# Moving the first layer norm's work for six pairs, the first similarities, and two weight transfers in a fused decoder layer

## The chip, the cores and the metric

The kernel runs on one core of one Trainium2 chip. The metric is the time in device microseconds (us) of one execution; the median of three executions of the kernel before is 451.37 us (450.81 to 451.44). A core has five engines with a program of their own each: TensorE (PE: matmuls and transposes), VectorE (DVE), ScalarE (ACT), GpSimd (POOL) and SyncE (SP, which here only issues DMA transfers). The engines meet through semaphores: an instruction waits until a semaphore has reached a number, and raises one when it is done.

## The reference, cut to what matters

One post-norm decoder layer over 32 sequences of 56 tokens, width 128, in float32:

```
x = layernorm(x + self_attention(x))        # 16 heads, FAVOR+ features
x = layernorm(x + cross_attention(x, ctx))  # ctx: 32 x 1500 x 128
x = layernorm(x + mixture_of_experts(x))    # 8 experts, top 2
layernorm(x) = (x - mean) / sqrt(var + 1e-5)
```

In self attention each head's features are `exp(xw - max) * exp(-|x|^2 / 2) + 1e-6`. In cross attention the similarity of token i and context row j is a sum of a row term, a column term and a weighted product, and it goes through a softmax over j.

## The kernel before

The 32 sequences are worked as 16 pairs: a pair fills the 128 partitions with two sequences of 56 tokens padded to 64. The order on every engine is written out by hand, and each engine runs its list in that order.

**Start.** SP issues the transfers one after the other: `projT`, Wq, Wk, the turned x of pair 0, three weight matrices, the turned x of pairs 1 to 3, x itself with its padding (`res`), the rest of the turned x, then the context. ACT's queue brings `woT` and `bo_b`. PE first multiplies Wq and Wk into the projection (L918, the composite weights), then begins the pairs.

**Self attention** is a pipeline over pairs t. PE: q, k, v (L971), output projection of pair t-3 (L962), features (L980, two matmuls), numerators of pair t-2 (L947), turns of the features of t-1 (L929), key-value product of t-1 (L936), turn of the merged heads of t-2 (L956). DVE: residual and its statistics (L1309, L1311), norms (L1320), maxima (L1323, twice), merging heads (L1297, L1299, L1303), offsets and subtraction (L1329, L1334), masking the key-value product (L1291). ACT: squares, v, the exponential of the features (L662), copies out of PSUM. POOL adds 1e-6 to the key features (`key_epsilon`, L544), which L936 of the same pair waits for, and adds the output bias to x in four parts (L551). Before its first `key_epsilon`, POOL waits for x and the bias to land:

```
pool.wait_ge(out_weights_loaded, 16 * len(OUT_CONSTS))
pool.wait_ge(x_loaded, 64)
for q in range(PAIRS // QT):
    pool.tensor_tensor(part, part, bo_b..., ALU.add).then_inc(a_x_biased, 1)
    key_epsilon(q, q % 2)
```

**Between the attentions.** The statistics of all 16 pairs become mean and variance (`moments`, L1343), ACT takes the square root (`deviations`, L706, with the table of Sqrt), DVE the reciprocal (L1348) and normalizes pairs 0 and 1 (`norm1`, L1354), PE turns them (L995), ACT copies them (L710), the table of Exp is loaded again (L702), and DVE scales them to the left side of the similarities (`similarity_weights`, L1371). Meanwhile PE turns the context of pairs 0 and 1 (`turn_ctx`, L1005, six groups of four transposes each through two PSUM halves; ACT copies the even groups out, L717, DVE the odd ones, L1378).

**Cross attention** is a second pipeline over pairs (`cross`): similarities of pair p+1 (L1052, three groups), their maxima on DVE (L1384, L1391), exponentials on ACT (L731), turns of these (L1017; copies L1397 on DVE and L745 on ACT), values (L1033), and two pairs ahead the context's turns. The stages behind it (router, experts, last norm) are not touched.

Of the kernel before, what the change touches and what calls it, by code (L numbers as in the profile page):

```python
# [41 lines left out]
def build(nc, a, out):  # L42
# [27 lines left out]
    with ExitStack() as ctx:  # L70
# [63 lines left out]
        shift = sb("shift", [P, PAIRS])  # L134
        xn = sb("xn", [P, 2, P])
# [283 lines left out]
        WARM = 5  # L419
        XT_PARTS = [(0, 1), (1, 4), (4, PAIRS)]  # L420

        @block.sync
        def _(sp):

            sp.dma_start(projT[:, :], a["projT"]).then_inc(proj_loaded, 16)
            for i, n in enumerate(("Wq", "Wk")):
                sp.dma_start(wqk[:, i, :], a["L0_attn_" + n]).then_inc(qk_weights_loaded, 16)
# [10 lines left out]
            load_xT(1)  # L438
            sp.wait_ge(zero_made, 1)
# [62 lines left out]
        def _(pool):  # L502
# [44 lines left out]
            pool.wait_ge(out_weights_loaded, 16 * len(OUT_CONSTS))  # L547
            pool.wait_ge(x_loaded, 64)
            for q in range(PAIRS // QT):
                part = res[:, q * QT:(q + 1) * QT]  # L550
                pool.tensor_tensor(part, part, bo_b[:, :].unsqueeze(1).broadcast_to([P, QT, D]), ALU.add).then_inc(a_x_biased, 1)  # L551
                key_epsilon(q, q % 2)
            for t in range(PAIRS // QT, PAIRS):
                key_epsilon(t, t % 2)

# [95 lines left out]
        def _(act):  # L651
            for dst, src in OUT_CONSTS:
                act.dma_start(dst, src).then_inc(out_weights_loaded, 16)
# [21 lines left out]

            def attention(t, k):
# [93 lines left out]
            deviations(1, 0, PAIRS)  # L770
            turned_ctx(1, 1, 0)
            turned_x(0)
            ready_table(ACT.Exp)
            turned_ctx(1, 1, 2)
            turned_x(1)
            turned_ctx(1, 1, 4)
            for g in range(NG):
                exponentials(0, g)
# [10 lines left out]
            def deviations_z(q):  # L789
                part = slice(q * QT, (q + 1) * QT)  # L790
                act.wait_ge(ln_moments, q + 2)
                act.activation(rstd[:, part], mv[:, part, 1], ACT.Sqrt, bias=eps5[:, :]).then_inc(ln_deviation, 1)
# [110 lines left out]
            deviations(6, 0, QT)  # L903
            for q in range(1, PAIRS // QT):
                deviations(q + 6, q * QT, (q + 1) * QT)
                last_rows(q - 1)
# [3 lines left out]
        def _(pe):  # L910
# [78 lines left out]
            def turn_x(p):  # L989
                pe.wait_ge(b_xn, p + 1)  # L990
                if p >= 3:
                    pe.wait_ge(b_hqT, p - 2)
                elif p >= 1:
                    pe.wait_ge(b_xnT, p)
                pe.transpose(psO, xn[:, p % 2], ident[:, :]).then_inc(b_x_turned, 1)  # L995
# [47 lines left out]
            def similarities(p, g):  # L1043
                u = p % 2
                if g == 0:
                    pe.wait_ge(b_xw, p + 1)
                    pe.wait_ge(b_ctx_even, 3 * p + 3)
                    pe.wait_ge(b_ctx_odd, 3 * p + 3)
                if not before(p, 1):
# [28 lines left out]

            for t in range(PAIRS):
                attention(t, t % 2)  # L1080

# [3 lines left out]
            pe.wait_ge(a_shifted, 2 * PAIRS)  # L1085
            turn_ctx(0, 0, 0)
            turn_merged(PAIRS - 2, 0)
            turn_ctx(0, 0, 1)
            out_projection(PAIRS - 2, 0)
            turn_ctx(0, 0, 2)  # L1090
            numerators(PAIRS - 1, 1)
# [5 lines left out]
            for g in range(2):  # L1097
                turn_ctx(1, 1, g)
            pe.wait_ge(a_res, PAIRS)
            pe.wait_ge(a_squared, PAIRS)  # L1100
            turn_x(0)
            for g in range(2, 4):
                turn_ctx(1, 1, g)
            turn_x(1)
            for g in range(4, 6):
                turn_ctx(1, 1, g)
            for g in range(NG):
                similarities(0, g)
            for p in range(PAIRS):
                cross(p)  # L1110
# [155 lines left out]
        def _(dve):  # L1266
# [143 lines left out]
            def cross(p):  # L1410
# [14 lines left out]
                if p + 3 < PAIRS:  # L1425
                    norm1(p + 3)
                    row_term(p + 3)

            for t in range(PAIRS):
                attention(t, t % 4)  # L1430

# [3 lines left out]
            dve.wait_ge(a_stats, PAIRS - 2)  # L1435
            moments(0, PAIRS - 2)
# [5 lines left out]
            dve.wait_ge(a_stats, PAIRS)  # L1442
            moments(PAIRS - 2, PAIRS).then_inc(ln_moments, 1)
            turned_ctx(0, 0, 5)
            inverse_deviations(1, 0, PAIRS)
            norm1(0)
            norm1(1)
            dve.wait_ge(late_loaded, 16 * len(LATE))
            turned_ctx(1, 1, 1)
            similarity_weights(0)  # L1450
            row_term(0)
            turned_ctx(1, 1, 3)
            similarity_weights(1)
            row_term(1)
            turned_ctx(1, 1, 5)
            for g in range(NG):
                maxima(0, g)
            row_maxima(0)
            norm1(2)
# [40 lines left out]
            def norm2(q):  # L1500

                part = slice(q * QT, (q + 1) * QT)
                inverse_deviations(q + 2, q * QT, (q + 1) * QT)
                dve.scalar_tensor_tensor(out=shift[:, part], in0=mv[:, part, 0], scalar=-1.0, in1=rstd[:, part],
                                         op0=ALU.mult, op1=ALU.mult).then_inc(ln_shift, 1)
# [219 lines left out]
            def last_norm(q):  # L1725
                part = slice(q * QT, (q + 1) * QT)
                inverse_deviations(q + 6, q * QT, (q + 1) * QT)
# [42 lines left out]
```

## Time and profile before

| | us |
|---|---|
| median of three runs | 451.37 |
| the profiled execution | 452.93 |
| its span in the trace | 450.9 |
| PE busy | 382.2 (85%) |
| DVE busy | 311.9 (69%) |
| ACT busy | 228.9 (51%) |
| POOL busy | 138.2 (31%) |

The chain that ended last is PE for 77% of the span and DVE for 8%. Self attention fills the trace from about 8 to 94 us, the passage to cross attention from 94 to 114, and cross attention's steady pairs run from there to 256 us. Behind that come the router (to about 322 us) and the experts. A row of the timeline is: start in us, duration in us, engine, line, operation, what it writes and reads, and in brackets the idle time of the engine before it and what ended that.

### The profile page before, as it was taken

Reading aid. Unit: us, or ns where it says so; the run is one execution under the profiler, and the core shown is the slowest. Engines: PE = TensorE matmul, PEld = TensorE weight load, DVE = VectorE, ACT = ScalarE, POOL = GpSimd, SP = SyncE. Lnnn points to the kernel's source line nnn. Section 1 sums busy time; section 2 is a strip of 40 time slices with the busy share of each in tenths; the row PEclk is TensorE's granted clock in tenths of the full one; section 3 lists DMA queues with packets and bytes.
Section 4 is the critical chain, followed back from the end, with each engine's and each line's share of the span. In section 5 each row is a group of like instructions: output and inputs, shape, how many; then the busy total and the mean of one; then the engine's idle time right before and its main releaser. Section 6 shows DMA issues by size and latency. Waiting matters only on the chain.

```text
span 450.9 us, 10353 instructions
## 1 busy us (share of the span) xinstructions
PE 382.2 (85%) x3237; PEld 301.2 (67%) x3238; DVE 311.9 (69%) x967; ACT 228.9 (51%) x590; POOL 138.2 (31%) x189
## 2 busy tenths in 40 slices
PE   7699999987999999999999898441399999999700
PEld 4366656664777888778886665340399999999700
DVE  2699999976777666776566336779467777777626
ACT  2355565555544555544554315453166666666504
POOL 4341112200000100001100120306746777776441
PEclk9899999999999999999999999755599999999955
DMA  6999910000365556665550150411111111112063
GB/s 135 212 256 220 381 50 1 1 1 1 85 178 152 139 148 186 167 185 140 138 138 1 42 146 0 133 55 12 25 33 40 43 48 45 48 40 49 17 185 83
DMA packets 33972, 44.64 MB, mean 99 GB/s; under 512 B 12650, under 2 KB 26733, under 8 KB 33932
## 3 DMA queue, kind: packets, MB, share of 16 engines
q1 hardware_dynamic: 31404, 39.72, 33.8%
q0 software_dynamic: 2240, 4.28, 3.8%
q8 instruction: 22, 0.36, 0.4%
q14 instruction: 18, 0.15, 0.1%
q10 hardware_dynamic: 288, 0.13, 0.1%
HBM read 38.74 MB, written 5.70 MB: 99 GB/s over the span
## 4 chain that ended last, share of the span: by engine, by line
PE 77%; DVE 8%; DMA 4%; ACT 3%; POOL 3%; issue 2%; SPq 2%; DVEq 0%; ACTq 0%; POOLq 0%
PE PS L1236 14%; PE PS L1052 9%; PE PS L1033 9%; PE PS L1005 9%; PE PS L1246 7%; PE PS L980 6%; PE PS L1017 4%; PE PS L936 4%; PE PS L1122 2%; PE PS L971 2%; PE PS L947 2%; PE PS L929 2%; POOL turned L614 2%; DMA wide<-in_x 2%; DMA wide<-expert_rows 1%
## 5 line engine op out<-in xcount | busy, mean ns | idle before, releaser
L1236 PE MATMUL PS<-xgT,arena 128*128 128x128 f32 x560 | 70.3, 280 | 0.0
L1236 PEld LDWEIGHTS PS<-xgT,arena 128*128 128x128 f32 x560 | 67.5, 197 | 0.0
L731 ACT ACTIVATE mid<-PS,nm 128x500 f32<-128x500 f32 x48 | 31.9, 673 | 55.2 <-DVE nm L1391 55.2
L1378 DVE COPY turned<-PS 128x500 f32<-128x500 f32 x48 | 32.5, 677 | 37.2 <-PE PS L1005 37.1
L1005 PE MATMUL PS<-ident,arena 125*128 125x125 f32 x384 | 51.2, 274 | 2.3 <-ACT turned L717 1.6
L1033 PEld LDWEIGHTS PS<-arena,mid 125*64 125x64 f32 x768 | 43.0, 137 | 8.4 <-issue 8.3
L1005 PEld LDWEIGHTS PS<-ident,arena 125*128 125x128 f32 x384 | 41.3, 141 | 7.4 <-issue 2.7
L875 ACT ACTIVATE turned<-PS,b1c 128x128 f32<-128x128 f32 x140 | 39.9, 368 | 11.6 <-PE PS L1236 10.1
L1033 PE MATMUL PS<-arena,mid 125*64 125x128 f32 x768 | 44.7, 273 | 0.0
L568 POOL TENSOR_TENSOR rm_all<-rs,nm 128x1 f32<-128x1 f32 x16 | 3.7, 234 | 133.7 <-DVE nm L1391 133.7
L1672 DVE SCALAR_TENSOR_TENSOR turned<-PS,b1c,turned 128x128 f32<-128x128 f32 x140 | 39.4, 344 | 7.3 <-PE PS L1236 3.9
L1052 PE MATMUL PS<-turned,xw 128*64 128x500 f32 x192 | 43.8, 591 | 0.0
L633 POOL DMA_INDIRECT expert_rows<-ys,sidx x35 | 35.4, 1011 | 24.7 <-DVE ys L1686 22.6
L625 POOL DMA_INDIRECT xg<-x_rows,gidx x35 | 36.1, 1031 | 14.5 <-issue 10.1
L1246 PE MATMUL PS<-arena,turned 128*128 x280 | 38.1, 279 | 1.0 <-DVE turned L1672 1.0
L1246 PEld LDWEIGHTS PS<-arena,turned 128*128 128x128 f32 x280 | 34.1, 192 | 1.8 <-issue 1.4
L1384 DVE TENSOR_REDUCE m<-PS 128x1 f32<-128x500 f32 x48 | 32.6, 678 | 3.9 <-PE PS L1052 3.2
L544 POOL TENSOR_TENSOR phi<-phi,eps 128x512 f32<-128x512 f32 x16 | 16.6, 1039 | 56.3 <-ACT phi L662 56.3
L980 PE MATMUL PS<-wfeat,wide 128*128 128x512 f32 x64 | 31.1, 610 | 1.1 <-DVE phi L1334 1.1
L717 ACT ACTIVATE turned<-PS 128x500 f32<-128x500 f32 x48 | 28.2, 588 | 4.3 <-PE PS L1005 4.3
L1017 PE MATMUL PS<-ident,mid 128*125 128x128 f32 x192 | 26.9, 276 | 1.4 <-ACT mid L731 0.8
L1397 DVE COPY mid<-PS 125x512 f32<-125x512 f32 x32 | 21.8, 682 | 6.7 <-PE PS L1017 6.7
(218 smaller groups left out, 667.8 us busy)
## 6 DMA issues: line engine op xcount, KB each, us to landing
arena<-in_ctx SPq DMA_DIRECT2D x32, 672.0 KB
w1s<-in_L_ffn_W SPq DMA_DIRECT2D x8, 512.0 KB, 7.0
arena<-in_ctx SPq DMA_DIRECT2D x32, 78.0 KB
arena<-in_L_ffn_W SPq DMA_DIRECT2D x8, 256.0 KB, 4.9
x_rows<-xnT SPq DMA_DIRECT2D x2, 1024.0 KB, 7.0
wide<-expert_rows SPq DMA_DIRECT2D x8, 256.0 KB, 5.9
wide<-in_x SPq DMA_DIRECT2D x2, 448.0 KB
out<-wide SPq DMA_DIRECT2D x8, 112.0 KB
```

What stands on the lines that cost most here:

```text
L625: pool.indirect_dma_start(xg[:, r], None, x2d, bass.IndirectOffsetOnAxis(ap=gidx[:, k:k + 1], axis=0), bounds_check=top_row, oob_is_err=Fa ...
L633: pool.indirect_dma_start(yd, bass.IndirectOffsetOnAxis(ap=sidx[:, k:k + 1], axis=0), ys[:, r], None, bounds_check=top_row, oob_is_err=Fal ...
L875: last = act.activation(g2[:, u, c * P:(c + 1) * P], PS[:, 2 + 2 * u, c * P:(c + 1) * P], ACT.Gelu_apprx_tanh, bias=b1c[:, bass.ds(e * 2 * ...
L980: pe.matmul(psF[:, i * HM:(i + 1) * HM], xT[:, t], wfeat[:, i, :], start=True, stop=True).then_inc(done, 1)
L1005: last = pe.transpose(psC[:, g % 2, c * JP:(c + 1) * JP], cx[0:JP, k, g // 3, (g % 3) * CG + c], ident[0:JP, 0:JP])
L1017: last = pe.transpose(psE[0:JP, g % 2, c * P:(c + 1) * P], ex[:, j:j + JP], ident[:, :])
L1033: last = pe.matmul(psO[b * HALF:(b + 1) * HALF], etT[0:JP, g, c, b * HALF:(b + 1) * HALF], cx[0:JP, k, b, g * CG + c], start=(g == 0 and c ...
L1052: last = pe.matmul(psS[b * HALF:(b + 1) * HALF, g], xw[:, u, b * HALF:(b + 1) * HALF], cxT[:, u, b, g * W:(g + 1) * W], start=True, stop=True)
L1236: last = pe.matmul(PS[:, 1 + 2 * u + half, c * P:(c + 1) * P], w1t[:, u, half * F + c * P:half * F + (c + 1) * P], xgT[:, u], start=True, ...
L1246: last = pe.matmul(PS[:, 6 + u, 0:P], gg[:, u, f * P:(f + 1) * P], w2s[:, e, f, :], start=(f == 0), stop=(f == FT - 1))
L1384: dve.tensor_reduce(m3[:, g:g + 1], psS[:, g], AX.X, ALU.max).then_inc(b_group_max, 1)
L1672: last = dve.scalar_tensor_tensor(out=gg[:, u, part], in0=PS[:, 1 + 2 * u, part], scalar=b1c[:, bass.ds(e * 2 * FT + c, 1)], in1=g2[:, u, ...
```

## The change

It has four parts.

1. Queues: Wk is issued by ACT; `woT` and `bo_b` are issued by SP, behind the turned x of pairs 1 to 3 and ahead of x itself. POOL's `key_epsilon` of pairs 0 and 1 stand ahead of the wait for x and the bias; the four bias parts follow pairs 1, 3, 5 and 7.
2. Pairs 0 to 3 get mean, variance and 1/deviation on DVE within self attention: a first guess from the bits of the variance (`first_root`, behind pair 7) and three Newton steps (`better_root`, behind pairs 8, 9 and 10). Pairs 0 and 1 are normalized behind pair 11, turned by PE behind pair 12 into PSUM bank 5, copied by ACT behind pair 13, and scaled by DVE behind pair 14. The other twelve pairs get the same 12 instructions and 12 `bn_aggr` at the end of `cross(0)`. Square root, reciprocal and the two table loads between the attentions are gone. ACT's loop over pairs of self attention is written out.
3. Between the attentions, the numerators and the merged turn stand one context group earlier or later.
4. Pair 0's similarities come right after pair 0's context; the six groups of pair 1 follow them, and ACT's exponentials of pair 0 stand among its copies of pair 1's context.

```diff
-            for i, n in enumerate(("Wq", "Wk")):
-                sp.dma_start(wqk[:, i, :], a["L0_attn_" + n]).then_inc(qk_weights_loaded, 16)
+            sp.dma_start(wqk[:, 0, :], a["L0_attn_Wq"]).then_inc(qk_weights_loaded, 16)
...
             load_xT(1)
+            for dst, src in OUT_CONSTS:
+                sp.dma_start(dst, src).then_inc(out_weights_loaded, 16)
...
-            for dst, src in OUT_CONSTS:
-                act.dma_start(dst, src).then_inc(out_weights_loaded, 16)
+            act.dma_start(wqk[:, 1, :], a["L0_attn_Wk"]).then_inc(qk_weights_loaded, 16)
...
-            tiles(act, PAIRS, 2, attention, head=6)
+            for t in range(PAIRS):
+                attention(t, t % 2)
+                if t == FIRST_ROWS + 1:
+                    first_turned_x()
...
+            def first_root(first, end):
+                part = slice(first, end)
+                link(moments(first, end))
+                link(dve.tensor_scalar(spread[:, part], mv[:, part, 1], 1e-5, None, ALU.add))
+                link(dve.tensor_scalar(root[:, part].bitcast(I32), spread[:, part].bitcast(I32), 1, None,
+                                       ALU.logical_shift_right))
+                link(dve.tensor_scalar(rstd[:, part].bitcast(I32), root[:, part].bitcast(I32), -1.0, float(0x5f3759df),
+                                       ALU.mult, ALU.add))
+
+            def better_root(first, end):
+                part = slice(first, end)
+                link(dve.tensor_tensor(root[:, part], rstd[:, part], rstd[:, part], ALU.mult))
+                link(dve.scalar_tensor_tensor(out=root[:, part], in0=root[:, part], scalar=-0.5, in1=spread[:, part],
+                                              op0=ALU.mult, op1=ALU.mult))
+                link(dve.scalar_tensor_tensor(out=rstd[:, part], in0=root[:, part], scalar=1.5, in1=rstd[:, part],
+                                              op0=ALU.add, op1=ALU.mult))
...
+                if p == 0:
+                    dve.wait_ge(a_stats, PAIRS)
+                    first_root(CR, PAIRS)
+                    better_root(CR, PAIRS)
+                    better_root(CR, PAIRS)
+                    better_root(CR, PAIRS)
 
             for t in range(PAIRS):
                 attention(t, t % 4)
+                if t == FIRST_ROWS - 5:
+                    dve.wait_ge(a_stats, CR)
+                    first_root(0, CR)
+                if FIRST_ROWS - 5 < t < FIRST_ROWS - 1:
+                    better_root(0, CR)
+                if t == FIRST_ROWS - 1:
+                    norm1(0)
+                    norm1(1)
+                if t == FIRST_ROWS + 2:
+                    dve.wait_ge(late_loaded, 16 * len(LATE))
+                    similarity_weights(0)
+                    similarity_weights(1)
```

On POOL at the start of self attention, before (`phi` is the features, `wide` is x; the first row is the bias):

```order
L551 TENSOR_TENSOR wide<-wide,bo_b 128x512
L544 TENSOR_TENSOR phi<-phi,eps 128x512
L551 TENSOR_TENSOR wide<-wide,bo_b 128x512
L544 TENSOR_TENSOR phi<-phi,eps 128x512
L551 TENSOR_TENSOR wide<-wide,bo_b 128x512
```

and now:

```order
L548 TENSOR_TENSOR phi<-phi,eps 128x512 x2
L558 TENSOR_TENSOR wide<-wide,bo_b 128x512
L548 TENSOR_TENSOR phi<-phi,eps 128x512 x2
L558 TENSOR_TENSOR wide<-wide,bo_b 128x512
L548 TENSOR_TENSOR phi<-phi,eps 128x512 x2
```

Two `key_epsilon` stand ahead of the first bias, and two between any two biases.

On PE between the attentions, before (`arena` is the context, `mg` the merged heads, `xn` a normalized pair; L1052 is pair 0's similarities):

```order
L936 MATMUL PS<-vv,phi 128x72 x4
L1005 MATMUL PS<-ident,arena 128x125 x4
L956 MATMUL PS<-ident,mg 128x128
L1005 MATMUL PS<-ident,arena 128x125 x4
L962 MATMUL PS<-woT,mgT 128x128
L1005 MATMUL PS<-ident,arena 128x125 x4
L947 MATMUL PS<-kvs,phT 64x36 x8
...
L962 MATMUL PS<-woT,mgT 128x128
L1005 MATMUL PS<-ident,arena 128x125 x12
L995 MATMUL PS<-ident,xn 128x128
L1005 MATMUL PS<-ident,arena 128x125 x8
L995 MATMUL PS<-ident,xn 128x128
L1005 MATMUL PS<-ident,arena 128x125 x8
L1052 MATMUL PS<-turned,xw 64x500 x6
```

and now (L1013 is the context's turn, L1063 the similarities):

```order
L944 MATMUL PS<-vv,phi 128x72 x4
L964 MATMUL PS<-ident,mg 128x128
L1013 MATMUL PS<-ident,arena 128x125 x8
L970 MATMUL PS<-woT,mgT 128x128
L955 MATMUL PS<-kvs,phT 64x36 x8
L1013 MATMUL PS<-ident,arena 128x125 x8
L964 MATMUL PS<-ident,mg 128x128
L1013 MATMUL PS<-ident,arena 128x125 x4
L970 MATMUL PS<-woT,mgT 128x128
L1013 MATMUL PS<-ident,arena 128x125 x4
L1063 MATMUL PS<-turned,xw 64x500 x6
L1013 MATMUL PS<-ident,arena 128x125 x32
```

The similarities stand behind six groups of context and no turn of `xn`; the 32 transposes behind them are pair 1's six groups and pair 2's first two.

On DVE behind pair 8 of self attention (now; before, L1291 was followed at once by L1309):

```order
L1301 TENSOR_TENSOR kvs<-PS,kvmask 128x288
L1367 TENSOR_TENSOR root<-rstd 128x4
L1368 SCALAR_TENSOR_TENSOR root<-root,spread 128x4
L1370 SCALAR_TENSOR_TENSOR rstd<-root,rstd 128x4
L1319 TENSOR_TENSOR wide<-PS,wide 128x128
L1321 BN_STATS st<-wide 128x6
```

Three linked instructions stand between one pair's last step and the next pair's first.

## Rows read from the trace of the kernel before

**Rows 1.** Chain of waits, 0 to 30 us: start, us, what.
```profile
17.80 1.30 PE PS L936 x8
...
20.47 2.50 PE PS L980 x4
...
25.98 1.72 PE PS L980 x4
```

**Rows 2.** Busy time by stretch: stretch, length, PE, PEld, DVE, ACT, POOL, PEclk, DMA share, GB/s.
```profile
19.00:20.00 1.00, 1.00 (x3) 0.66 (x3) 0.46 (x1) 0.00 (x0) 0.00 (x0) 0.50 1.02 240
```

**Rows 3.** Timeline, start of self attention.
```profile
1.29 0.43 SPq L427 DMA_DIRECT2D wqk<-in_L_attn_Wq  x1
...
5.06 3.55 PE L918 MATMUL PS<-pblk,wqk 128*128 128x512 f32 x4 [1.43 <-DMA wqk<-in_L_attn_Wk]
...
13.29 1.06 ACT L662 ACTIVATE phi<-phi 128x1024 f32<-128x1024 f32 x1 [0.80 <-DVE phi L1334]
...
14.53 0.60 PE L929 MATMUL PS<-ident,phi 128*128 128x128 f32 x4
...
15.38 1.27 POOL L551 TENSOR_TENSOR wide<-wide,bo_b 128x512 f32<-128x512 f32 x1 [8.87 <-DMA wide<-in_x]
15.46 1.24 DVE L1329 TENSOR_TENSOR cc<-mx,nr 128x32 f32<-128x32 f32 x1
```

**Rows 4.** DMA issues of 0 to 20 us: KB each, median us to landing.
```profile
wqk<-in_L_attn_Wq SPq DMA_DIRECT2D x1, 64.0 KB, 3.1
```

**Rows 5.** Timeline, one iteration of self attention.
```profile
69.21 0.29 DVE L1303 TENSOR_TENSOR mg<-PS,rden 128x128 f32<-128x128 f32 x1
...
70.16 0.27 PE L956 MATMUL PS<-ident,mg 128*128 128x128 f32 x1
```

**Rows 6.** Waits of 30 to 92 us: us in total, times, longest.
```profile
DVE mx L1323 <- PE PS L980: 1.7, 10, 0.2
DVE wide L1309 <- PE PS L962: 0.9, 5, 0.2
```

**Rows 7.** Timeline, DVE: aggregation, two norms, and linked small instructions of the router.
```profile
94.79 1.03 DVE L1343 BATCH_NORM_AGGREGATE mv<-st 128x2 f32<-128x6 f32 x14
...
101.21 0.60 DVE L1354 TENSOR_SCALAR xn<-wide,mv,rstd 128x128 f32<-128x128 f32 x2
...
282.23 0.17 DVE L1518 TENSOR_SCALAR rstat<-rstat 128x4 f32<-128x4 f32 x1
282.43 0.43 DVE L1519 TENSOR_TENSOR turned<-turned,rstat 128x256 f32<-128x256 f32 x1
```

**Rows 8.** Timeline, between the attentions.
```profile
91.02 1.06 ACT L662 ACTIVATE phi<-phi 128x1024 f32<-128x1024 f32 x1 [0.15 <-DVE phi L1334]
...
99.28 1.28 ACT L706 ACT_TABLE_LOAD   x1
99.43 0.29 DVE L1311 BATCH_NORM_STATS2 st<-wide 128x6 f32<-128x128 f32 x1
...
105.36 2.74 PE L1052 MATMUL PS<-turned,xw 128*64 128x500 f32 x12
...
109.05 0.68 ACT L731 ACTIVATE mid<-PS,nm 128x500 f32<-128x500 f32 x1 [3.42 <-DVE nm L1391]
...
114.09 2.73 PE L1052 MATMUL PS<-turned,xw 128*64 128x500 f32 x12
```

**Rows 9.** Page, costliest groups: busy us, mean ns of one, idle before.
```profile
L1378 DVE COPY turned<-PS 128x500 f32<-128x500 f32 x48 | 32.5, 677 | 37.2 <-PE PS L1005 37.1
...
L717 ACT ACTIVATE turned<-PS 128x500 f32<-128x500 f32 x48 | 28.2, 588 | 4.3 <-PE PS L1005 4.3
```

**Rows 10.** Timeline, PE and DVE, cross attention's second pair.
```profile
119.38 1.07 PE L1005 MATMUL PS<-ident,arena 125*128 125x125 f32 x8
...
120.49 0.68 DVE L1378 COPY turned<-PS 128x500 f32<-128x500 f32 x1 [1.97 <-PE PS L1005]
...
122.13 0.60 PE L1017 MATMUL PS<-ident,mid 128*125 128x128 f32 x4
```

More of the change, by code:

```diff
@@ L134, in build @@
         shift = sb("shift", [P, PAIRS])
+        spread = sb("spread", [P, PAIRS])
+        root = sb("root", [P, PAIRS])
         xn = sb("xn", [P, 2, P])
@@ L419, in build @@
         WARM = 5
+        FIRST_ROWS = 12
         XT_PARTS = [(0, 1), (1, 4), (4, PAIRS)]
@@ L545, in key_epsilon @@
                                    ALU.add).then_inc(a_key_eps, 1)
[L547 to L553, printed above, removed]
-                key_epsilon(t, t % 2)
+            for t in range(PAIRS):
+                key_epsilon(t, t % 2)
+                if t == 1:
+                    pool.wait_ge(out_weights_loaded, 16 * len(OUT_CONSTS))
+                    pool.wait_ge(x_loaded, 64)
+                if t % 2 == 1 and t // 2 < PAIRS // QT:
+                    part = res[:, t // 2 * QT:(t // 2 + 1) * QT]
+                    pool.tensor_tensor(part, part, bo_b[:, :].unsqueeze(1).broadcast_to([P, QT, D]),
+                                       ALU.add).then_inc(a_x_biased, 1)
             def products(p):
@@ L674, in mT_copy, with first_turned_x @@
                 act.activation(mgT[:, k], psW[:, 0:P], ACT.Copy).then_inc(a_merged_copied, 1)
+            def first_turned_x():
+                act.wait_ge(b_x_turned, 2)
+                act.activation(xnT[:, 0:2].rearrange("p t i -> p (t i)"), PS[:, 5, 0:2 * P], ACT.Copy).then_inc(b_xnT, 2)
             def attention(t, k):
@@ L693, in attention @@
                     phT_copy(t - 1, 1 - k)
-            tiles(act, PAIRS, 2, attention, head=6)
+            for t in range(PAIRS):
+                attention(t, t % 2)
+                if t == FIRST_ROWS + 1:
+                    first_turned_x()
             mT_copy(PAIRS - 3, 1)
@@ L769, in _ @@
             turned_ctx(0, 0, 4)
-            deviations(1, 0, PAIRS)
             turned_ctx(1, 1, 0)
-            turned_x(0)
-            ready_table(ACT.Exp)
             turned_ctx(1, 1, 2)
-            turned_x(1)
+            exponentials(0, 0)
             turned_ctx(1, 1, 4)
-            for g in range(NG):
-                exponentials(0, g)
+            exponentials(0, 1)
+            exponentials(0, 2)
             for p in range(PAIRS):
@@ L901, in last_rows @@
                 last.then_inc(o_rows_act, 1)
-            deviations(6, 0, QT)
+            deviations(5, 0, QT)
             for q in range(1, PAIRS // QT):
-                deviations(q + 6, q * QT, (q + 1) * QT)
+                deviations(q + 5, q * QT, (q + 1) * QT)
                 last_rows(q - 1)
@@ L992, in turn_x @@
                     pe.wait_ge(b_hqT, p - 2)
-                elif p >= 1:
-                    pe.wait_ge(b_xnT, p)
+                else:
+                    pe.wait_ge(a_res, PAIRS)
                 pe.transpose(psO, xn[:, p % 2], ident[:, :]).then_inc(b_x_turned, 1)
@@ L1048, in similarities @@
                     pe.wait_ge(b_ctx_odd, 3 * p + 3)
+                    if p == 0:
+                        pe.wait_ge(a_squared, PAIRS)
+                        pe.wait_ge(a_v_kept, 2 * PAIRS)
                 if not before(p, 1):
@@ L1077, in cross, with first_turn_x @@
                     values(p, g)
+            def first_turn_x(p):
+                pe.wait_ge(b_xn, p + 1)
+                pe.transpose(PS[:, 5, p * P:(p + 1) * P], xn[:, p], ident[:, :]).then_inc(b_x_turned, 1)
             for t in range(PAIRS):
                 attention(t, t % 2)
+                if t == FIRST_ROWS:
+                    first_turn_x(0)
+                    first_turn_x(1)
             out_projection(PAIRS - 3, 1)
@@ L1096, in _ @@
             turn_ctx(0, 0, 5)
[L1097 to L1106, printed above, removed]
             for g in range(NG):
                 similarities(0, g)
+            for g in range(6):
+                turn_ctx(1, 1, g)
             for p in range(PAIRS):
@@ L1458, in _ @@
             row_maxima(0)
+            turned_ctx(1, 1, 1)
+            turned_ctx(1, 1, 3)
+            turned_ctx(1, 1, 5)
             norm1(2)
```

24 lines of the change are left out of this document (6 added, 18 removed).

## The prediction

> **What bounds the kernel now.** I read the chain of waits first, then the timeline of three places the change touches, then the waits by pairs of engines.
>
> PE ends the chain, but with holes. At the start PE ends the turns of pair 0's features at 14.53 + 0.60 = 15.13 [rows 3] and begins the key-value product L936 only at 17.80 [rows 1]. It waits for POOL, which sat idle 8.87 us until x landed and then put the bias of four pairs (15.38, 1.27 us) ahead of pair 0's `key_epsilon` [rows 3]. The hole is paid twice: after it the granted clock reads 0.50 [rows 2], the lower level, 1.2 GHz, and the features of one pair take 2.50 us on the chain against 1.72 later [rows 1].
>
> Within self attention PE is the bound, and DVE nearly so: in the 12 iterations from 30 to 92 us, about 5 us each, DVE waited 1.7 us for the features and 0.9 us for the output projection [rows 6], 2.6 / 12 = 0.22 us per iteration. What DVE can be late by is set at the merged heads: they end at 69.21 + 0.29 = 69.50 and PE turns them at 70.16 [rows 5], so about 0.65 us.
>
> Between the attentions the chain leaves PE: the last statistics, a table load, a square root, a reciprocal, a norm, a turn, a second table load, and only at 105.36 the first similarities [rows 8].
>
> **Part by part.** All sums are against the profiled execution, 452.93; the median of the runs shown, 451.37, stands 1.56 below it, and the difference is carried over at the end.
>
> *Queues and POOL.* Before, PE's first product waited for Wk to 5.06 [rows 3]. Wk moves to ACT, whose queue starts with SP's first transfer, so it goes out ahead of Wq; Wq, issued at 1.29 [rows 3] with 3.1 us to landing [rows 4], comes at 4.39 and becomes the later one. I begin the product at 4.49: 0.57 us earlier. The bounds are 0 (Wq is slowed by sharing) and 1.1 (Wq lands faster with `woT` and `bo_b` out of the way). The Trainium skill, "DMA: Bandwidth & Descriptors", section "Issuing engines are not separate DMA queues", says that a second issuing engine saves issue time only, which is small. By it this term would be one issue, 0.43 as L427 takes [rows 3], 0.14 less than my value. No run shown here separates it.
>
> Everything to pair 0's exponential moves with it: that ends at 13.29 + 1.06 - 0.57 = 13.78. POOL can now start at once; its 1.04 us end at about 14.87 and L936 starts at 14.93, against 17.80: 2.87 us in all, 0.57 of them from Wk. PE is then idle 0.4 us instead of 2.7, so I let the clock stay up. That saves 2.50 - 1.72 = 0.78 on the features [rows 1] and, at the same clock, about 0.3 on the shorter products before them: 1.1. So the start gives 2.87 + 1.1 = 4.0; if the clock falls as before, 2.9.
>
> x now lands about 0.45 us later (two issues go in ahead of it, one goes out, each as long as L427's [rows 3]), near 15.7. POOL asks for it behind the second `key_epsilon`, near 20: four microseconds of cover. The cover gone, the hole would come back in pair 2. The four biases now fall into iterations 2, 4, 6 and 8, and a bias beside DVE's offsets L1329 stretches them: 1.24 us in the row [rows 3]. DVE then starts the subtraction up to 1 us late, but the merged heads come before it in the same iteration and have 0.65 + 0.22 in the next: I count 0, at most 0.6 for the four.
>
> *Newton on DVE within self attention.* No row has these instructions. Small linked ones of the router start 0.20 us apart (282.23 to 282.43) [rows 7]; I take 0.2 each. `first_root`: four aggregations at 1.03 / 14 [rows 7] with a tail, 0.4, and three instructions, 0.6: 1.0 us behind pair 7. `better_root`: 0.6 behind pairs 8, 9, 10. Two norms: 0.60 [rows 7] behind pair 11. Two scalings of the same shape: 0.62 behind pair 14. DVE wins back 0.22 per iteration and may lag 0.65 before PE stalls. Iteration 8: 1.0 - 0.22 = 0.78, PE stalls 0.13, the lag stays at 0.65. Iterations 9 to 11: 0.6 - 0.22, about 0.4 each. Iteration 12: 0.38. Together 1.7. PE's two extra turns in iteration 12 cost about 0.15 each (a quarter of 0.60 for four [rows 3]): 0.3, while DVE catches up. The lag is gone by pair 14; the scalings make it 0.62 - 0.22 = 0.4 at pair 15, where nothing is slack: the last exponential starts as soon as DVE is done [rows 8]. ACT's copy of the two turns lies in its idle time. Sum 1.7 + 0.3 + 0.4 = 2.4 us lost. Bounds: 1.2 (nothing before iteration 10) and 4.1 (no instruction hidden: 1.0 + 1.8 + 0.6 + 0.62).
>
> *Between the attentions.* In before's clock, counted from the last L936. The chain up to the last residual is unchanged: its statistics end at 99.43 + 0.29 = 99.72 [rows 8]. Then only DVE's last copy of pair 0's context (0.67, [rows 9]) is left, and the similarities start at 100.4 instead of 105.36 [rows 8]: 4.96 us earlier. The aggregation of 14 pairs (1.03) is gone from DVE, too, but lay in a wait. Not all of the 4.96 survives, since pair 1's six groups, which before lay in the hole, now follow. The similarities take 2.7 of PE (to 103.1); groups 0 and 1 end at 104.0; from there each engine's next group waits for its last copy (0.59 on ACT, 0.68 on DVE [rows 9]): 2 at 104.7, 3 at 105.1, 4 at 105.9, 5 at 106.4. ACT is free for the first exponential only behind its second copy, at 105.4; by the old distance (109.05 - 105.36 [rows 8]) it could start at 104.1. Pair 2's six groups with the turns of the exponentials then run to 110.9, each pair of groups again behind a copy. So pair 1's similarities start at 110.9, before 114.09 [rows 8]: 3.25 us gained. Bounds: 2.0 (another 1.2 lost at the copies) and 4.96.
>
> *Newton for twelve pairs in `cross(0)`.* DVE does 12 aggregations (0.07 each, with the tail 1.0) and 12 linked instructions (2.4): 3.4 us at the end of the pair. There DVE waits 1.97 us before its copy at 120.49 [rows 10]. So this copy comes 1.4 late. Behind it on DVE are the copies of the turned exponentials and of group 3. PE, having done groups 0 and 1 (119.38, 1.07 [rows 10]), stalls at group 3, then at the third turn of exponentials, 122.13 [rows 10], which moves to 123.2; DVE's wait ahead of its next copy takes back some. Lost: 0.95 us. Bounds 0 and 1.9 (1.4 and a collision with POOL).
>
> *Sum.* -4.0 + 2.4 - 3.25 + 0.95 = -3.9. Profiled: 449.0; as the median of runs, 451.37 - 3.9 = 447.5. Unrolling ACT's loop and the POOL order later on I cost at nothing: ACT idles more than a microsecond per iteration.
>
> **Rivals.** *The start or the passage gives less.* The clock falls though the hole is short (1.1 lost), or the exponentials behind ACT's copies hold pair 1 (1.2 lost). For it: 0.4 us of idle remain in the start and PE is still waiting between copies; against it: the 0.50 in the trace came behind a hole of 2.7 us. One of the two gives 448.6, both 449.8.
>
> *DVE hides its work.* If small instructions are shorter than 0.2 or lags cost PE less, self attention loses 1.2 and `cross(0)` 0.3: -4.0 + 1.2 - 3.25 + 0.3 = -5.75, 445.6. For it: DVE's busy share is below PE's in both stages; against it: 0.22 us of waiting per iteration is all that is seen.
>
> *Slower: the linked instructions are dear.* 24 linked instructions stand on a DVE that is late already, so each 0.1 us above 0.2 costs 2.4 us. At 0.36 the gain is gone; at 0.45, 453.5. For it: an instruction of DVE beside POOL's bias took 1.24 us [rows 3]. The Trainium skill, "SBUF — State Buffer", section "Who interferes with whom", says that a DVE instruction with two SBUF inputs and a POOL instruction that reads SBUF lock one another out for the whole instruction. The trace agrees with it (1.24 us). The three instructions of each Newton step have two such inputs, so by that rule a step beside POOL's 1.04 us would wait up to that long. Against it: the steps stand at an iteration's end, where POOL has finished its addition and the next exponential is not done; in `cross(0)` POOL has a copy of a pair only.
>
> **How the numbers follow.** Forecast 0.62, less gain 0.20, hidden work 0.12, slower 0.06. The forecast's own range is 446.3 to 448.6. The range reaches to both neighbours, 445.3 to 449.7. No change is what lies within 0.2%, 0.9 us, about what a measurement of this kernel can tell. Faster: 0.62 + 0.19 + 0.12, less a margin for a cause not seen, 0.88; same 0.06; slower 0.06.
>
> **What would show it.** After: L936 of pair 0 near 15 with POOL's `key_epsilon` ahead of the first bias, no stretch at clock 0.50 around 20 us, self attention's iterations 5.0 us long except 8 to 12 with about 0.4 more; the Newton instructions 0.2 us apart; the first similarities 5 us earlier and pair 1's 3.25 us earlier, both counted from self attention's last L936; no table load between; a hole of PE of about 1 us in `cross(1)`. Wrong it is if the first iterations keep their length, if iterations 8 to 12 take 6 us, or if pair 1's similarities come no earlier by that count.

## The result, and the profile after

The changed kernel takes 446.31 us in the median of 4 runs (446.17 to 446.70), the kernel before 451.39 on the same chip (450.81 to 451.44): ratio 0.9892, 95% interval 0.9875 to 0.9909. The forecast was 447.5, with 445.3 to 449.7 as its range. The profiled execution of after took 446.7, its span is 445.0.

The start, from the timeline of after (start, length, engine and line, out<-in, count, idle before and its releaser):

```profile
0.81 0.41 ACTq L657 DMA_DIRECT2D wqk<-in_L_attn_Wk  x1
...
2.95 0.73 DVE L1289 TENSOR_TENSOR pblk<-projT,headmask 128x512 f32<-128x512 f32 x1 [1.67 <-DMA projT<-in_projT]
...
3.73 3.50 PE L926 MATMUL PS<-pblk,wqk 128*128 128x512 f32 x4
...
13.05 1.04 POOL L548 TENSOR_TENSOR phi<-phi,eps 128x512 f32<-128x512 f32 x1 [6.62 <-ACT phi L666]
...
14.23 1.08 PE L944 MATMUL PS<-vv,phi 128*128 128x72 f32 x8 [0.48 <-POOL phi L548]
```

Against [rows 1, 3]: POOL now waits for ACT and no longer for x, and pair 0's key-value product comes at 14.23 instead of 17.80. The first product waits for DVE's `pblk` (2.95 + 0.73 = 3.68) and for no weight. The DMA issues of 0 to 20 us show why (against [rows 4]; last column, issue to landing):

```profile
wqk<-in_L_attn_Wk ACTq DMA_DIRECT2D x1, 64.0 KB, 1.9
wqk<-in_L_attn_Wq SPq DMA_DIRECT2D x1, 64.0 KB, 2.1
```

The same stretch as [rows 2] and its neighbour, by windows; PEclk is the eighth figure of each row (behind length, five busy shares with counts):

```profile
19.00:20.00 1.00, 0.82 (x8) 0.85 (x9) 1.00 (x2) 0.63 (x1) 1.00 (x2) 1.00 1.07 227
20.00:21.00 1.00, 1.00 (x8) 0.67 (x7) 0.97 (x2) 0.28 (x1) 0.31 (x1) 1.00 0.90 215
```

The granted clock is 1.00 (2.4 GHz) where it was 0.50.

Self attention, PE's key-value product of pairs 7 to 13 in the timeline of after; the distances are the lengths of the iterations behind pairs 7 to 12:

```profile
49.24 1.08 PE L944 MATMUL PS<-vv,phi 128*128 128x72 f32 x8
54.56 1.08 PE L944 MATMUL PS<-vv,phi 128*128 128x72 f32 x8
59.67 1.08 PE L944 MATMUL PS<-vv,phi 128*128 128x72 f32 x8
64.78 1.08 PE L944 MATMUL PS<-vv,phi 128*128 128x72 f32 x8
70.00 1.08 PE L944 MATMUL PS<-vv,phi 128*128 128x72 f32 x8
75.24 1.08 PE L944 MATMUL PS<-vv,phi 128*128 128x72 f32 x8
80.25 0.97 PE L944 MATMUL PS<-vv,phi 128*128 128x72 f32 x7
```

They are 5.32, 5.11, 5.11, 5.22, 5.24 and 5.01: the added work costs 0.95 us over five iterations that would take 5.01. DVE there:

```profile
46.52 0.37 DVE L1353 BATCH_NORM_AGGREGATE mv<-st 128x2 f32<-128x6 f32 x4
46.92 0.17 DVE L1359 TENSOR_SCALAR spread<-mv 128x4 f32<-128x4 f32 x1
...
47.53 0.29 DVE L1319 TENSOR_TENSOR wide<-PS,wide 128x128 f32<-128x128 f32 x1
...
48.38 1.28 DVE L1333 TENSOR_REDUCE mx<-PS 128x16 f32<-128x512 f32 x2
...
52.06 0.15 DVE L1367 TENSOR_TENSOR root<-rstd 128x4 f32<-128x4 f32 x1
52.24 0.16 DVE L1368 SCALAR_TENSOR_TENSOR root<-root,spread 128x4 f32<-128x4 f32 x1
52.44 0.16 DVE L1370 SCALAR_TENSOR_TENSOR rstd<-root,rstd 128x4 f32<-128x4 f32 x1
52.63 0.29 DVE L1319 TENSOR_TENSOR wide<-PS,wide 128x128 f32<-128x128 f32 x1
```

`first_root` takes 47.53 - 46.52 = 1.0 us and a `better_root` 52.63 - 52.06 = 0.57: the linked instructions cost what was taken from [rows 7].

Between the attentions (against [rows 8]):

```profile
86.93 1.06 ACT L666 ACTIVATE phi<-phi 128x1024 f32<-128x1024 f32 x1 [0.17 <-DVE phi L1344]
...
95.22 0.66 DVE L1405 COPY turned<-PS 128x500 f32<-128x500 f32 x1
...
96.09 2.74 PE L1063 MATMUL PS<-turned,xw 128*64 128x500 f32 x12 [1.02 <-issue]
...
101.25 0.67 ACT L742 ACTIVATE mid<-PS,nm 128x500 f32<-128x500 f32 x1
...
103.22 0.68 ACT L742 ACTIVATE mid<-PS,nm 128x500 f32<-128x500 f32 x1
...
103.88 0.59 ACT L728 ACTIVATE turned<-PS 128x500 f32<-128x500 f32 x1
...
107.17 2.74 PE L1063 MATMUL PS<-turned,xw 128*64 128x500 f32 x12
```

No table load is left there. The last key-value product, the origin of the count, starts at 89.20 (before 93.29): pair 0's similarities come 6.89 behind it (before 105.36 - 93.29 = 12.07), pair 1's 17.97 (before 20.80). ACT's three exponentials (101.25 to 103.9) now stand between its copies.

`cross(0)`, with the Newton root of twelve pairs (against [rows 10]):

```profile
111.53 0.90 DVE L1353 BATCH_NORM_AGGREGATE mv<-st 128x2 f32<-128x6 f32 x12
...
114.72 0.17 DVE L1370 SCALAR_TENSOR_TENSOR rstd<-root,rstd 128x12 f32<-128x12 f32 x1
114.92 0.68 DVE L1405 COPY turned<-PS 128x500 f32<-128x500 f32 x1
...
115.66 0.65 PE L1013 MATMUL PS<-ident,arena 125*128 125x125 f32 x4 [0.71 <-DVE turned L1405]
...
117.91 2.74 PE L1063 MATMUL PS<-turned,xw 128*64 128x500 f32 x12
```

The root occupies DVE from 111.53 to 114.9, 3.4 us as predicted, and the copy behind it makes PE wait. Pair 2's similarities start 10.74 behind pair 1's (before 9.57).

Added up: pair 1's key-value product 4.81 earlier, self attention from there to its last product 0.72 longer (70.02 against 69.30), the passage 2.83 shorter, `cross(0)` 1.17 longer: 5.75; the rest of the kernel gives 0.15, and the spans differ by 5.9. The medians differ by 5.1. The execution profiled of before lay 1.5 above its median, that of after 0.4, so this pair shows more than the medians do.

### The profile page after: what moved, and what is told of

It reads as the page before. It is cut to its first block, busy times and chain, and to the rows that moved or that the text cites. A ratio compares the mean times of both kernels' runs of the same rounds, so it can differ in the third digit from the quotient of the medians.

```text
span 445.0 us, 10341 instructions
## 1 busy us (share of the span) xinstructions
PE 381.7 (86%) x3237; PEld 301.5 (68%) x3238; DVE 314.7 (71%) x990; ACT 225.8 (51%) x585; POOL 137.8 (31%) x189
## 4 chain that ended last, share of the span: by engine, by line
PE 72%; DVE 16%; issue 4%; POOL 3%; ACT 3%; DMA 2%; DVEq 0%; ACTq 0%; SPq 0%; POOLq 0%
PE PS L1246 14%; PE PS L1063 10%; PE PS L1013 9%; PE PS L1041 9%; PE PS L1256 7%; PE PS L1025 5%; PE PS L988 3%; PE PS L1132 2%; PE PS L944 2%; DVE mx L1333 2%; POOL turned L619 2%; PE PS L979 1%; DVE phi L1344 1%; PE PS L955 1%; PE PS L937 1%
## 5 line engine op out<-in xcount | busy, mean ns | idle before, releaser
L1013 PE MATMUL PS<-ident,arena 125*128 125x125 f32 x384 | 51.5, 275 | 1.4 <-DVE turned L1405 0.7
L1013 PEld LDWEIGHTS PS<-ident,arena 125*128 125x128 f32 x384 | 41.3, 141 | 6.9 <-issue 3.2
L883 ACT ACTIVATE turned<-PS,b1c 128x128 f32<-128x128 f32 x140 | 39.9, 367 | 11.7 <-PE PS L1246 10.5
L1063 PE MATMUL PS<-turned,xw 128*64 128x500 f32 x192 | 43.8, 591 | 1.0 <-issue 1.0
L1063 PEld LDWEIGHTS PS<-turned,xw 128*64 128x64 f32 x192 | 12.5, 136 | 21.1 <-issue 21.0
```

Of the source, the lines that this page charges most:

```text
L883: last = act.activation(g2[:, u, c * P:(c + 1) * P], PS[:, 2 + 2 * u, c * P:(c + 1) * P], ACT.Gelu_apprx_tanh, bias=b1c[:, bass.ds(e * 2 * ...
L1013: last = pe.transpose(psC[:, g % 2, c * JP:(c + 1) * JP], cx[0:JP, k, g // 3, (g % 3) * CG + c], ident[0:JP, 0:JP])
```

## The experiments

The distances below are counted as above, in the profiled execution of each run: *start* is pair 1's key-value product (before 23.99, after 19.18), *attention* from there to the last one (69.30, 70.02), *passage* from that to pair 1's similarities (20.80, 17.97), *cross* on to pair 2's (9.57, 10.74).

**The start: queues, POOL's order, both.** Three kernels on the kernel before (451.54 us on that chip): the queue edits alone, POOL's loop alone, both.

```diff
-            for i, n in enumerate(("Wq", "Wk")):      # e1 and e3: Wk to ACT's queue,
+            sp.dma_start(wqk[:, 0, :], ...)           # woT and bo_b behind x's first loads on SP's
...
-            pool.wait_ge(x_loaded, 64)                # e2 and e3: ahead of key_epsilon(0) before,
+                if t == 1: pool.wait_ge(x_loaded, 64) # behind key_epsilon(1) now
```

> The kernel before with the queues of the change alone: Wk on ACT's queue, woT and bo_b on SP's ahead of x; POOL still waits for x before its first addition of 1e-6. Theory (the hole is POOL's wait for x): the first product of Wq and Wk starts 1.3 us earlier as in the changed kernel, but x lands about 0.4 us later, so pair 0's key-value product moves from 17.80 to about 18.2 and the kernel is 0.4 us slower, 451.8. Rival (the queues are worth what the first product gains): 1.3 us faster, 450.1.

> The kernel before with POOL's order alone: the first two additions of 1e-6 ahead of the wait for x, queues as before. Theory: pair 0's key-value product starts at 15.5 instead of 17.80 (2.3 us), the granted clock stays at 1.00 behind it (1.2 us), together 3.5 us: 447.9. Rival 1 (the clock falls all the same): 2.3 us, 449.1. Rival 2 (POOL's bias parts beside DVE's offsets cost what is won): under 1.5 us.

> The kernel before with queues and POOL's order, nothing else of the change. Theory: the two together are worth the changed kernel's start, 4.8 us: 446.6, so nearly the whole change, and the queues are worth 1.3 us once POOL no longer waits. The Newton steps and the moved similarities together would then be worth about 0.9 us by the traces (2.83 gained in the passage, 1.17 lost in cross attention's second pair, 0.72 lost in self attention). Rival (the terms were separated wrongly, the later parts carry more): above 448.

Queues alone: the first product came at 3.84, and nothing was won; the kernel was even a little slower, 0.9 us in the median (452.49 us, ratio 1.0033, 1.0005 to 1.0061). POOL's rows say why:

```profile
15.43 1.26 POOL L552 TENSOR_TENSOR wide<-wide,bo_b 128x512 f32<-128x512 f32 x1 [8.90 <-DMA wide<-in_x]
16.65 1.04 POOL L545 TENSOR_TENSOR phi<-phi,eps 128x512 f32<-128x512 f32 x1
...
17.83 1.95 PE L936 MATMUL PS<-vv,phi 128*128 128x72 f32 x8 [4.69 <-POOL phi L545]
```

What PE gained ahead of POOL (1.2 us by the earlier start, 0.8 by a first product of 2.79 us instead of 3.55) only lengthens its wait for POOL, 4.69 instead of 2.67. Behind the longer wait the granted clock reads 0.50 from 16 to 22 us (in the kernel before from 19 to 21), and pair 1's product comes 0.66 later than before, at 24.65.

POOL's order alone: start 3.58 earlier, of which 2.34 lie ahead of pair 0's product and 1.24 behind it, where the clock now stays up:

```profile
19.00:20.00 1.00, 1.00 (x20) 0.85 (x20) 0.97 (x3) 0.20 (x1) 0.73 (x1) 1.00 1.00 234
```

The stretches are the theory's 3.5. The time is not: 449.9 us, 0.9958 (0.9931 to 0.9985), is 1.6 us faster, less than either the theory or the first rival had. The profiled executions compared lie apart from the medians, that of before (452.93) 1.4 above, this one (448.42) 1.5 below; where the other executions differ is not in any trace.

Both: start 5.58 earlier (0.84 of it from a first product of 2.71 us, a length that differs between executions of one kernel, as the last section shows), 446.5 us, 0.9899 (0.9872 to 0.9927). The queues need POOL's order, and together the two are worth by the times as much as the whole change. By the stretches the other parts give 0.94 on balance (0.72 - 2.83 + 1.17), where the prediction's sum has a loss of 0.1; the times cannot tell the two apart.

**What moved Wq.** On the changed kernel, `woT` and `bo_b` go back to ACT's queue, behind Wk.

```diff
-            for dst, src in OUT_CONSTS:               # on SP
...
             act.dma_start(wqk[:, 1, :], a["L0_attn_Wk"]).then_inc(qk_weights_loaded, 16)
+            for dst, src in OUT_CONSTS:
+                act.dma_start(dst, src).then_inc(out_weights_loaded, 16)
```

> The changed kernel, with woT and bo_b issued by ACT again, behind Wk. In the changed kernel Wq landed 2.1 us after its issue and the first product began at 3.73, right behind DVE's pblk; in the kernel before Wq took 3.1 and the product began at 5.06. Theory: Wq is faster because fewer transfers are under way beside it; then with woT and bo_b out at 1.25 and 1.7 again Wq takes 2.7 us or more, lands at 4.0 or later, and the product begins at 4.1 to 4.5. Rival: only Wk's place counts; then Wq lands within 2.3 us, DVE's pblk stays the last, and the product begins at 3.7 to 3.85.

Wq landed in 2.5 us and the product began at 3.89, waiting 0.25 for it (one run, 445.62 us). So the rival is nearer: taking Wk out of SP's queue is worth 5.06 - 3.89 = 1.17, the place of the other two 0.16. The other traces hold up the first figure and not the second. In the three kernels that issue Wk from SP the product begins at 4.82, 5.06 and 5.12; in ten of the eleven that issue it from ACT it begins between 3.56 and 3.89, in the eleventh at 4.37, as `pblk` was late. A difference of 0.16 is within that scatter.

**ACT's loop written out,** on the kernel before.

```diff
-            tiles(act, PAIRS, 2, attention, head=6)
+            for t in range(PAIRS):
+                attention(t, t % 2)
```

> The kernel before with ACT's loop over pairs written out, nothing else. Theory: ACT idles in each iteration, so nothing moves: within 0.3 us of the kernel before, self attention's iterations 5.01 and 5.09 in turn as before. Rival: the loop's branches are what makes every second iteration 0.08 longer; then all are 5.01 and about 0.4 us is won.

From pair 2 on every iteration but the last took 5.01 or 5.02; in the kernel before four take 5.08 or 5.09, as many as ACT's loop has turns. The attention was 0.29 shorter, nearly the rival's 0.4. That part of the change was costed at nothing and gives 0.3. The time, 452.37 in one run, does not show it, because in this execution the passage was 1.64 longer: PE ran its last turns and pair 0's similarities at the lower clock.

```profile
103.86 1.90 PE L1006 MATMUL PS<-ident,arena 125*128 125x125 f32 x8 [1.15 <-ACT turned L718]
```

```profile
104.00:105.00 1.00, 1.00 (x6) 1.00 (x7) 0.56 (x3) 0.04 (x1) 0.00 (x0) 0.50 0.00 0
105.00:106.00 1.00, 1.00 (x6) 0.66 (x6) 0.21 (x1) 0.55 (x1) 0.00 (x0) 0.50 0.00 0
```

The first fence is its timeline, the second its windows: granted clock 0.50 (1.2 GHz), where the profiled execution of before had 1.00 in the same passage. Whether the loop or the execution makes that difference, one run cannot say; the changed kernel has the loop written out, too, and no trace of it or of its variants shows the lower clock there.

**The Newton steps in self attention left out,** on the changed kernel (`first_root` stays).

```diff
-                if FIRST_ROWS - 5 < t < FIRST_ROWS - 1:
-                    better_root(0, CR)
```

> The changed kernel without the three Newton steps of pairs 0 to 3 within self attention (nine linked instructions left out; those pairs keep the first guess, so their norms differ). Theory A (DVE has about 0.47 us to spare per iteration, since instructions that do not wait also begin before their predecessor ends): the stretched iterations behind pairs 8 to 10 (5.11, 5.11, 5.22) fall back to about 5.01, while the 5.32 behind first_root stays: 0.4 us gained. Theory B, as in the prediction (only the 0.22 us of waits can be used): about 0.4 us per step, 1.2 us gained.

Attention 69.62 against 70.02 (one run, 445.61 us): nine linked instructions, 1.7 us on DVE, cost PE 0.4, the figure of theory A. What is left over 5.01 are the iteration with `first_root` (5.32) and the one with PE's two extra turns (5.23).

**The Newton steps for twelve pairs left out,** on the changed kernel.

```diff
-                    better_root(CR, PAIRS)            # three in cross(0)
```

> The changed kernel without the three Newton steps of pairs 4 to 15 in cross(0) (nine linked instructions left out; aggregation and first guess stay, so the norms differ). Theory: what is left, 1.5 us, fits into DVE's wait of 1.97 us, so PE's hole in the next pair goes and pair 2's similarities start 9.57 behind pair 1's instead of 10.74: 1.2 us gained. Rival (the longer pair comes from the passage before it, with ACT behind): 10.3 or more stays.

Cross fell from 10.74 to 9.58, within 0.01 of the length of before (one run, 445.70 us): the 1.17 are these steps' doing. The aggregations and the first guess that stay, 1.5 us, fit into DVE's wait.

**The similarities back behind pair 1's context,** on the changed kernel (ACT's exponentials and DVE's maxima with them).

```diff
+            for g in range(6): turn_ctx(1, 1, g)
             for g in range(NG):
                 similarities(0, g)
-            for g in range(6): turn_ctx(1, 1, g)
```

> The changed kernel with pair 0's similarities behind pair 1's six context groups again (ACT's copies all ahead of the exponentials, DVE's ahead of the maxima), all else as in the change. Theory (putting them ahead is what saves the passage, as it takes PE to the similarities 5 us earlier): similarities of pair 0 start 4 us later, and of what the passage won little is left: pair 1's similarities 2 us later, 448.3. Rival (pair 0's maxima and exponentials were hidden either way; what saves is that no norm, square root or table load stands in the passage): pair 1's similarities come within 0.6 us of the changed kernel's, 446.3 to 446.9.

Passage 18.87: 0.90 longer than in the changed kernel, 1.93 shorter than before. Neither figure was right, and the rival's (0.6 at most) is the nearer. So of the 2.83 that the passage wins, 0.90 come from the order and 1.93 from the rest: what is no longer in it (statistics, square root, norms, turns of x, table loads) and the third part of the change, the places of the numerators and the merged turn. No run took these apart. The time, 447.61, ratio 0.9906 (0.9872 to 0.9941), cannot tell the two orders apart by itself.

**Both Newton roots spread out.** Four kernels on one chip (before: 451.0): the changed kernel again; the twelve pairs' root divided (ten aggregations behind self attention's last mask; two aggregations, the first guess and one step among pair 1's copies; the other two steps in `cross(0)`); the four pairs' root as an aggregation behind pair 6 and two linked instructions an iteration behind pairs 7 to 12, with the two scalings behind self attention; both.

```diff
+            moments(CR, PAIRS - 2)                    # e6, e10: behind self attention
+            first_root(CR, PAIRS, PAIRS - 2)          # behind turned_ctx(1, 1, 1)
+            better_root(CR, PAIRS)                    # behind turned_ctx(1, 1, 3)
...
-                    first_root(0, CR)                 # e9, e10
+                    link(moments(0, CR))
+                if CR + 2 < t < CR + 9:               # two of 12 instructions a pair
+                    for i in range(2):
+                        link(first_steps[2 * (t - CR - 3) + i]())
```

> The changed kernel once more, to stand on one chip beside the next three: 446.3.

> The changed kernel with the twelve pairs' chain taken apart: ten aggregations behind the last key-value mask, where DVE waits 0.7 us for the output projection; two aggregations and the first guess behind DVE's first copy of pair 1's context, one Newton step behind the second, where it waits 0.74 us each; two steps left at the end of cross(0), 1.2 us in a wait of 1.97. Theory (the 3.4 us in one place overran the wait): the second pair takes 9.6 us instead of 10.74, the passage is at most 0.2 longer: 1.0 us gained, 445.3. Rival (the passage is as tight as that, each instruction there costs its length): gains and losses cancel, 446.2.

> The changed kernel with the four pairs' chain at two linked instructions an iteration, behind pairs 7 to 12 (aggregation behind pair 6, norms behind 13, turns behind 14, the scalings in DVE's wait for the last output projection). The same instructions, 0.4 us per iteration. Theory A (0.47 us to spare per iteration): every iteration stays at 5.01 but for the one with the two turns, 0.7 us gained: 445.6. Theory B (0.22 to spare): 0.18 per iteration over six iterations is lost once the lag is used up, nothing gained: 446.3.

> Both spread chains together. Theory: the two gains add, 1.7 us: 444.6. Rival (the ten aggregations and the scalings in the passage meet the same chain): 445.3 or more.

| kernel | attention | passage | cross | us | ratio to before (95%) |
|---|---|---|---|---|---|
| changed, again | 70.04 | 17.96 | 10.74 | 446.88 | 0.9907 (0.9883 to 0.9930) |
| twelve spread | 70.03 | 18.24 | 9.57 | 446.14 | 0.9893 (0.9868 to 0.9918) |
| four spread | 69.65 | 17.96 | 10.73 | 446.40 | 0.9893 (0.9868 to 0.9917) |
| both | 69.65 | 18.10 | 9.58 | 445.69 | 0.9874 (0.9851 to 0.9897) |

In the traces the first gives 0.9 (1.17 less 0.28 in the passage), the second 0.39 (half of what its theory A had), both 1.4 (1.7 expected). The medians go the same way, but their intervals overlap that of the changed kernel: "both" is the fastest median of the kernels with several runs and beats the kernel before; that it beats the changed one is shown by the stretches alone. In the four-spread kernel two iterations in self attention still took 5.22 and 5.20, the one behind pair 6 and the one behind pair 8. Ahead of both, a bias of POOL ran beside DVE's offsets L1339:

```profile
40.13 1.07 DVE L1339 TENSOR_TENSOR cc<-mx,nr 128x32 f32<-128x32 f32 x1
...
42.80 0.37 DVE L1353 BATCH_NORM_AGGREGATE mv<-st 128x2 f32<-128x6 f32 x4
...
50.10 1.27 POOL L558 TENSOR_TENSOR wide<-wide,bo_b 128x512 f32<-128x512 f32 x1
...
50.87 0.54 DVE L1339 TENSOR_TENSOR cc<-mx,nr 128x32 f32<-128x32 f32 x1
```

L1339 takes 0.18 where no bias runs and 1.07 and 0.54 here (the first beside a bias from 39.87 to 41.15), as L1329 took 1.24 in [rows 3]. Together with the aggregation in the one case and two linked instructions in the other, that makes DVE late: its merged heads end 0.06 and 0.05 us ahead of PE's turn of them in these two iterations, against 0.2 to 0.5 in the others with linked instructions. No run moved the biases to test it.

## Why the prediction came out right

The time lies within the range, at the lower edge of the forecast's own (446.3 to 448.6). Of the mechanisms, POOL's order, the clock, the passage and `cross(0)` were those forecast; the wait that ends last at the first product and DVE's slack in self attention were not. That the time fits better than the terms is in part luck: carried to the median as the prediction does it, the traces' -5.75 would give 445.6, close to the lower end of 445.3.

| term | predicted | trace |
|---|---|---|
| first product | -0.57 | -1.33 |
| POOL's order, to pair 0's product | -2.30 | -2.24 |
| clock and shorter products, to pair 1's | -1.1 | -1.24 |
| self attention | +2.4 | +0.72 |
| passage | -3.25 | -2.83 |
| `cross(0)` | +0.95 | +1.17 |
| sum | -3.9 | -5.75 |

**First product: mis-sized, beyond its bound of 1.1.** "Wq [...] with 3.1 us to landing" carried a duration from one execution over to another queue, and made Wq the last thing waited for. It landed in 2.1, and what the product waits for is DVE's `pblk`. That Wq itself is faster for the queues' sake is not shown: with the queues of before it took 3.1, 3.0 and 2.3 in three executions. What is shown is the place of Wk: behind `projT` and Wq on SP it took 2.9 to 3.2 to land, first on ACT 1.9 to 2.1 in eleven executions, and it goes out 0.96 earlier (0.81 instead of 1.77). The rule weighed beside it (the Trainium skill, "DMA: Bandwidth & Descriptors", "Issuing engines are not separate DMA queues") would have given 0.43; the start of 3.89 with only Wk moved, 1.17 earlier, does not agree, and the measurement decides. Alone the term is worth nothing, as the queues' run shows.

**POOL's order and the clock: right.** The four biases in iterations cost nothing by themselves: all iterations up to pair 7 take 4.95 to 5.01. But they use up lag, as the next paragraph shows.

**Self attention: the step that failed.** "DVE wins back 0.22 per iteration" took the waits of [rows 6] for all of DVE's slack. With 0.57 of Newton work DVE went round in 57.16 - 52.06 = 5.10 us (the start at 52.06 stands above), and its merged heads ended only 0.05 ahead of PE's turn of them, so DVE was what PE waited for:

```profile
56.80 0.45 DVE L1301 TENSOR_TENSOR kvs<-PS,kvmask 128x288 f32<-128x288 f32 x1
57.16 0.15 DVE L1367 TENSOR_TENSOR root<-rstd 128x4 f32<-128x4 f32 x1
```

Its own work thus is 5.10 - 0.57 = 4.53, and against 5.01 it can spare 0.48. Where that lies is seen in an iteration of the kernel before:

```profile
67.25 0.69 DVE L1323 TENSOR_REDUCE mx<-PS 128x16 f32<-128x512 f32 x1
68.11 0.69 DVE L1323 TENSOR_REDUCE mx<-PS 128x16 f32<-128x512 f32 x1 [0.17 <-PE PS L980]
...
70.84 0.45 DVE L1291 TENSOR_TENSOR kvs<-PS,kvmask 128x288 f32<-128x288 f32 x1
...
71.41 0.29 DVE L1309 TENSOR_TENSOR wide<-PS,wide 128x128 f32<-128x128 f32 x1
```

The maxima start 0.86 apart, the residual L1309 starts 0.57 behind the mask. Where nothing is waited for, these distances are 0.60 (two maxima take 1.28 together above, 0.68 each alone, since the second starts before the first ends) and 0.36 (56.80 to 57.16). The two differences, 0.26 and 0.21, are the slack; the rows count as waits only part of it. The run without the steps agrees: 1.7 us of work in three iterations should cost 3 x (0.57 - 0.48) = 0.27 and cost 0.40; the 0.12 between them fell into the third step's iteration (5.22), where DVE's L1344 started 0.34 behind L1339 instead of 0.21, for a reason not found.

The lag that PE allows was off the other way. The 0.65 of [rows 5] come from an iteration with no bias ahead of it. `first_root` follows one in which L1339 stood beside a bias:

```profile
39.08 1.27 POOL L558 TENSOR_TENSOR wide<-wide,bo_b 128x512 f32<-128x512 f32 x1
...
39.34 1.06 DVE L1339 TENSOR_TENSOR cc<-mx,nr 128x32 f32<-128x32 f32 x1
...
44.53 0.29 DVE L1313 TENSOR_TENSOR mg<-PS,rden 128x128 f32<-128x128 f32 x1
...
45.15 0.27 PE L964 MATMUL PS<-ident,mg 128*128 128x128 f32 x1
```

The merged heads end at 44.82 and have 0.33 left. So `first_root` cost 0.31 where 0.13 was predicted, each step 0.10 to 0.21 where it was 0.4. The two scalings, priced at 0.4, cost nothing: the last exponential waited 0.17 for DVE against 0.15 in [rows 8]. ACT's loop written out gave 0.3 beside. Adding these, 0.95 - 0.3 = 0.65 of the measured 0.72; the iteration behind pair 1 makes up the rest, 5.01 instead of 4.94, as it does with POOL's order alone.

**Passage: right, 0.4 too large.** Pair 0's similarities came 5.18 earlier (4.96 predicted), pair 1's 2.83 (3.25). Their distance is 11.08 against 10.5 predicted; ACT's copy at 103.88 stood behind two exponentials, where the working let only one be in the way. That this accounts for all of it was not tried.

**`cross(0)`: right, 0.2 too small.**

**The rivals.** *DVE hides its work* was right in self attention (it said a loss of 1.2) and wrong in `cross(0)` (0.3 said, 1.17 measured). Its 445.6 is nearer to the median than the forecast's 447.5, but that its sum, -5.75, is that of the traces is chance: its errors, 0.8 and 0.5 one way and 0.4 and 0.9 the other, cancel. *The start or the passage gives less* holds for 0.4 in the passage. *Slower* is out: the linked instructions stand 0.18 to 0.21 apart, with 4 columns and with 12. The lock beside POOL was not put to the test by them, since no step of the changed kernel runs beside an instruction of POOL, as the prediction's argument against it had it.

## What to carry to other kernels

An earlier transfer gains only if every engine behind it lets the gain through: by the medians the queues alone lost 0.9 us, POOL's order alone gave 1.6, both gave 5.0. The waits in a trace are a lower bound of an engine's slack; its period with known extra work in it, once the others wait for it, gives the slack itself. And a duration from issue to landing is not a property of the transfer: Wk's went with its place in the queues (2.9 to 3.2 or 1.9 to 2.1 us), and Wq's went from 2.3 to 3.1 us with the queues unchanged.

## What the runs showed of the hardware that was not expected

The first product, the same four instructions at granted clock 1.00, took from 2.46 us to 3.71 in different executions. The changed kernel alone had 3.50 in the trace above and 2.46 in a second one; the two rows are that one and the four-spread kernel's:

```profile
3.78 2.46 PE L926 MATMUL PS<-pblk,wqk 128*128 128x512 f32 x4
```

```profile
4.37 3.67 PE L926 MATMUL PS<-pblk,wqk 128*128 128x512 f32 x4 [0.73 <-DVE pblk L1289]
```

That moves the whole execution by 1.2 us, more than most edits here are worth, and is why the stretches were compared and not the spans; its cause stays open. Also, the clock fell in the passage in one execution (the run with ACT's loop written out), at a price of 1.6 us, though the passage's work is that of the kernel before, which kept it in its profiled execution. The kernel before itself is not steady in this: in 23 executions on one chip its mean granted clock lies between 0.921 and 0.933, its time between 449.65 and 453.95 us. In the passage the changed kernel's PE idles 1.7 us of 17 (90 to 107), that of the kernel before 3.7 of 20 (94 to 114), but whether that guards the clock was not tried.

DVE's offsets end when a bias of POOL beside them does: in seven places of two traces (the changed kernel and the four-spread one) L1339, 0.18 us alone, ended 0.04 to 0.06 us behind the bias, whether it had started 0.03 or 0.77 us into it.
